# Convolution, bucketed attention and expert layer on one core: five mixed iterations in place of six, and narrower moving operands for three products

## What was changed

Three products (rotation, attention output, fc2) lose the repeats in their moving operand: 32, 72 and 64 columns are streamed where 128, 144 and 128 were. The mixed iterations are five. In each but the first of them, fc1 and fc2 of group c stand ahead of the first burst, interleaved with rotation, queries and keys of b; the routing of the same group c stands between the bursts, interleaved with the scores of b, and its scatter begins there. Stage d is left only in iteration 5, which routes both group 2 and group 3. The bursts have 4 and 5, 5 and 5, 5 and 5, 5 and 5, and 2 and 30 tiles; the rounds keep their sizes.

```diff
+BURST_TILES = [(4, 5), (5, 5), (5, 5), (5, 5), (2, 8)]
 # SyncE and mix(), all engines
-    for i in range(MIX, NG + 3):
+    for i in range(MIX, NG + 2):
         groups = stages(i)
+        if i > MIX:
+            groups.pop("d", None)
 # GpSimd, iteration(): no scatter 5..15 of d in the last ramp iteration; mixed_iteration():
                 if i == MIX:
                     run(c, residual)
+                    scatter(MIX - 4, 5, 3)
                     run(d, rstd3)
+                    scatter(MIX - 4, 8, 2)
                     run(c, rstd2)
-                run(a, group_rstd)
+                    run(a, group_rstd)
+                    scatter(MIX - 4, 10, 6)
+                    run(b, unit_sum)
+                else:
+                    run(a, group_rstd)
+                    if i == MIX + 1:
+                        scatter(MIX - 2, 8, 8)
...
-                run(d, row_destinations)
-                run(d, scatter, 0, 8 if i < NG + 2 else 16)
+                if i == MIX:
+                    run(d, row_destinations)
+                    run(d, scatter, 0, 8)
+                else:
+                    run(c, row_destinations)
+                    run(c, scatter, 0, 6 if i < NG + 1 else 16)
                 burst(i, 1, in_second)          # the rest of c's scatter within it
 # TensorE
-                    last = mm(bk5[:, j * M:j * M + WIDE]..., n1t[:, j * P:(j + 1) * P], often, start=True, stop=True)
+                    last = mm(bk5[:, j * M:(j + 1) * M], n1t[:, j * P:(j + 1) * P], rot_aug[:, :], start=True, stop=True)
...
-                                  vblk[:, m, ch, :].unsqueeze(1).broadcast_to([P, 2, C + HEADS]),
+                        last = mm(bk5[:, at:at + C + HEADS], prob_t[:, p % 2, 2 * bp + ch, :], vblk[:, m, ch, :],
...
-                            last = mm(y_of(c)[:, j:j + n, :], ..., fc2_s[:, a, :].unsqueeze(1).broadcast_to([P, n, C]),
+                            last = mm(y_of(c)[:, j, :], hid[:, a, par, q * P:(q + 1) * P], fc2_s[:, a, :],
 # TensorE, mixed_iteration(), i > MIX (in iteration 5: attend, turn_n1, rotate, queries 0 of b, then
 # turn_wtok of d, router, turn_n2, fc1 and fc2 of c, all ahead of the first burst)
-                    run(d, turn_wtok)
+                    run(c, turn_n2)
                     turn_results(BURSTS[i - 1, 1][1] - 1)
                     run(b, turn_n1, 0)
-                run(b, turn_n1, 1)
-                run(d, router)
-                run(b, rotate)
...
+                    run(b, turn_n1, 1)
+                    run(c, fc1, 0)
+                    run(b, rotate)
+                    run(a, pair_means)
+                    run(b, queries, 0)
+                    run(c, fc1, 1)
+                    run(b, queries, 1)
+                    run(a, pair_variances)
+                    run(b, bucket_sums)
+                    run(c, fc2, 0)
+                    run(b, turn_pooled)
+                    run(c, fc2, 1)
+                    run(b, keys)
+                    turn_rows(BURSTS[i, 0][0])
+                    run(b, values)
                 burst(i, 0)
                 run(b, scores, 0)
                 turn_results(BURSTS[i, 0][1] - 1)
+                run(d, places)
+                run(c, turn_wtok)
                 run(b, scores, 1)
+                run(c, router)
...
-                run(c, fc1, 0)
                 run(b, attend, 0)
                 run(b, attend, 1)
                 run(b, turn_prob, 2)
                 run(b, turn_prob, 3)
-                run(c, fc1, 1)
+                run(c, places)
                 run(b, attend, 2)
                 run(b, attend, 3)
                 turn_rows(BURSTS[i, 1][0])
-                run(c, fc2)
                 burst(i, 1)
 # VectorE, mixed_iteration(), between the bursts
                 run(b, centre_scores, 0)
+                run(c, centre_logits)
                 run(b, centre_scores, 1)
                 run(b, centre_scores, 2)
+                run(c, first_pick)
                 run(b, centre_scores, 3)
-                run(d, row_places)
-                if i == NG + 2:
-                    run(d, schedule)
+                run(c, second_pick)
+                run(b, attended, 0)
                 run(a, centre1)
-                run(b, attended, 0)
+                run(c, row_places)
+                if i == NG + 1:
+                    run(c, schedule)
                 run(b, attended, 1)
-                run(c, centre3)                 # now ahead of the first burst
                 burst(i, 1, in_second)
...
-    for i in range(MIX, NG + 3):
-        n = ROUND_TILES[i - MIX + FIRST_ROUND]
-        half = 2 if i == NG + 2 else n // 2
-        last = i == NG + 2
-        table[i, 0] = (t, t + half)
-        table[i, 1] = (t + half, NT if last else t + n)
-        t += n
+    for i, (one, two) in zip(range(MIX, NG + 2), BURST_TILES):
+        table[i, 0] = (t, t + one)
+        table[i, 1] = (t + one, NT if i == NG + 1 else t + one + two)
+        t += one + two
```

More of the change, by code:

```diff
@@ L552, in burst @@
                 for t in range(first, end):
-                    if t > first:
-                        scatter_results(t - 1)
+                    if t > first + 1:
+                        scatter_results(t - 2)
                     between(t - first)
+                scatter_results(end - 2)
                 scatter_results(end - 1)
@@ L566, in iteration @@
                 run(d, scatter, 0, 5)
-                if last:
-                    run(d, scatter, 5, 11)
-                else:
+                if not last:
                     run(c, rstd3)
                 run(a, token_sum)
-                run(a, unit_sum)
+                if not last:
+                    run(a, unit_sum)
             def mixed_iteration(i, a=None, b=None, c=None, d=None):
@@ L576, in mixed_iteration @@
                     run(c, residual)
+                    scatter(MIX - 4, 5, 3)
                     run(d, rstd3)
+                    scatter(MIX - 4, 8, 2)
                     run(c, rstd2)
-                run(a, group_rstd)
+                    run(a, group_rstd)
[5 more added lines that the diff above has]
+                        scatter(MIX - 2, 8, 8)
                 def in_first(k):
-                    pass
+                    if k == 0:
+                        run(c, rstd3)
                 def in_second(k):
@@ L586, in in_second @@
                         run(a, token_rstd)
-                        run(c, rstd3)
                     if k == 1:
                         run(b, rstd2)
-                    if i < NG + 2:
-                        run(d, scatter, 8 + 2 * k, 2 if k < 4 else 0)
-                    if k == 3:
                         run(b, residual)
+                    if i == MIX:
+                        if k < 2:
+                            run(d, scatter, 8 + 4 * k, 4)
+                        if k == 2:
+                            run(c, row_destinations)
+                        if k == 2 or k == 3:
+                            run(c, scatter, 4 * k - 8, 4)
+                    elif i < NG + 1 and k < 4:
+                        run(c, scatter, 6 + 3 * k if k < 2 else 8 + 2 * k, 3 if k < 2 else 2)
+                    if k == 2:
                         run(a, token_sum)
@@ L726, in attend @@
                         at = (2 * (p % 2) + bp) * (C + HEADS)
-                        last = mm(bk5[:, at:at + 2 * (C + HEADS)].rearrange("p (r c) -> p r c", r=2),
-                                  prob_t[:, p % 2, 2 * bp + ch, :],
-                                  vblk[:, m, ch, :].unsqueeze(1).broadcast_to([P, 2, C + HEADS]),
+                        last = mm(bk5[:, at:at + C + HEADS], prob_t[:, p % 2, 2 * bp + ch, :], vblk[:, m, ch, :],
                                   start=ch == 0, stop=ch == 1)
@@ L744, in fc1 @@
                 if a == 0:
-                    wait(pe, pos_read, c)
+                    wait(pe, pos_read, c - 1 if c + 2 == MIX else c)
+                    if c + 2 > MIX:
+                        pe.wait_ge(ysum_ready, 2 * BURSTS[c + 1, 1][1])
                 for par in range(2):
@@ L751, in fc1, with fc2 @@
                         .then_inc(fc1_ready, 1)
-            def fc2(c):
+            def fc2(c, h):
                 pe.wait_ge(hid_ready, 4 * c + 4)
-                for q in range(NJ // 2):
+                for q in range(2 * h, 2 * h + 2):
                     for par in range(2):
                         j = 2 * q + par
-                        n = min(2, NJ - j)
                         for a in range(2):
-                            last = mm(y_of(c)[:, j:j + n, :], hid[:, a, par, q * P:(q + 1) * P],
-                                      fc2_s[:, a, :].unsqueeze(1).broadcast_to([P, n, C]),
+                            last = mm(y_of(c)[:, j, :], hid[:, a, par, q * P:(q + 1) * P], fc2_s[:, a, :],
                                       start=a == 0, stop=a == 1)
-                last.then_inc(y_ready, 1)
+                if h == 1:
```

(177 more changed lines are left out.)

3 lines of the change are left out of this document (removed).

## The computation

```
x = x + conv(group_norm(x));  t = tokens(x)
# attention block, on layer_norm(t)
x_   = layer_norm(t');  q = x_ @ q_w
bkt  = argmax([x_ @ rot, -(x_ @ rot)])              # 4 hashes x 8 buckets
pooled = mean of x_ over each bucket                # 32 rows for each image
k, v = split(pooled @ kv_w)
x2 = t' + softmax(q k^T * scale, masked) v
t  = t + x2 + gelu(layer_norm(x2) @ fc1 + b) @ fc2 + b2
# expert layer, on layer_norm(t)
p  = softmax(w @ router.T);  gates = top 2 of p, rescaled
t  = t + sum_e gates[e] * (silu(w @ w1[e].T) * (w @ w3[e].T)) @ w2[e].T
```

## Where the time went without the edit

| | |
|---|---|
| median of three runs | 840.74 us |
| profiled execution, its own time | 841.85 us |
| its span in the trace | 840.0 us |
| mean granted TensorE clock | 0.865 of full speed |
| busy: PE / PE weight loads / DVE | 650.4 / 485.5 / 472.5 us |
| busy: ACT / POOL | 371.7 / 368.6 us |
| PE's share of the chain that ended last | 49% |

### Profiler output for the unedited kernel

How to read it: one execution, slowest core, us unless ns; L and a number is a source line. 1 busy time by engine, 2 the same in 40 slices (tenths; PEclk the granted TensorE clock), 3 DMA queues, 4 the chain that set the end, 5 groups by cost and what they waited for, 6 DMA issues and landing times.

```text
span 840.0 us, 14175 instructions
## 1 busy us (share of the span) xinstructions
PE 650.4 (77%) x4582; PEld 485.5 (58%) x4582; DVE 472.5 (56%) x1206; ACT 371.7 (44%) x715; POOL 368.6 (44%) x378
## 2 busy tenths in 40 slices
PE   2587989780889868987899778947893886999960
PEld 2465868560668646775577556735572554777740
DVE  2355678681275855676576645644371753566545
ACT  1144546450365536544655454524442442554530
POOL 2213144767025581557255625371545372443450
PEclk9676969595599998999799978987796997999995
DMA  2000000113132223401430144014413474555418
GB/s 82 0 14 13 1 14 13 33 64 97 47 102 89 73 79 99 126 27 54 149 122 25 58 151 123 23 58 145 136 51 95 128 194 132 151 171 165 151 40 300
DMA packets 46618, 75.51 MB, mean 90 GB/s; under 512 B 7488, under 2 KB 30048, under 8 KB 46544
## 3 DMA queue, kind: packets, MB, share of 16 engines
q1 hardware_dynamic: 35600, 57.67, 22.9%
q0 software_dynamic: 8640, 12.74, 4.6%
q10 hardware_dynamic: 2304, 4.20, 1.3%
HBM read 58.56 MB, written 16.47 MB: 89 GB/s over the span
## 4 chain that ended last, share of the span: by engine, by line
PE 49%; DVE 14%; issue 13%; POOL 12%; DMA 5%; ACT 4%; SPq 2%; POOLq 0%; ACTq 0%; DVEq 0%
PE bk L845 18%; PE bk L858 8%; POOL expert_rows L536 5%; PE bk L727 3%; PE bk L760 3%; DVE units L1476 2%; POOL expert_results L544 2%; PE bk L701 2%; PE bk L636 2%; PE bk L801 2%; PE bk L750 2%; PE bk L865 2%; DMA srow<-expert_results 2%; POOL rr L491 1%; DMA xin<-expert_rows 1%
## 5 line engine op out<-in xcount | busy, mean ns | idle before, releaser
L544 POOL DMA_INDIRECT expert_results<-yout,xin x142 | 142.1, 1001 | 230.4 <-DVE yout L1487 199.9
L845 PE MATMUL bk<-xs,wbuf 64*128 64x256 f32 x1704 | 216.0, 402 | 17.7 <-ACT xs L1070 9.8
L1476 DVE TENSOR_TENSOR units<-bk,silu 128x512 f32<-128x512 f32 x213 | 142.7, 688 | 128.7 <-ACT silu L1081 126.1
L845 PEld LDWEIGHTS bk<-xs,wbuf 64*128 64x128 f32 x1704 | 170.3, 197 | 59.0 <-issue 25.4
L1081 ACT ACTIVATE silu<-bk 128x512 f32<-128x512 f32 x213 | 126.0, 597 | 106.3 <-PE bk L845 106.2
L536 POOL DMA_INDIRECT expert_rows<-srow,pos x128 | 127.4, 995 | 58.1 <-issue 36.4
L858 PE MATMUL bk<-units,wbuf 128*64 128x256 f32 x852 | 108.9, 391 | 3.6 <-DVE yout L1487 3.6
L858 PEld LDWEIGHTS bk<-units,wbuf 128*64 128x64 f32 x852 | 55.3, 137 | 37.1 <-issue 12.3
L1075 ACT ACTIVATE ysb<-bk 128x256 f32<-128x256 f32 x71 | 27.3, 384 | 94.2 <-PE bk L858 94.2
L801 PE MATMUL bk<-const,xin 128*128 128x128 f32 x142 | 32.6, 314 | 46.4 <-DMA xin<-expert_rows 42.7
L491 POOL TENSOR_TENSOR rr<-vare,c_mhalf 128x16 f32<-128x16 f32 x8 | 24.6, 3075 | 82.8 <-DVE vare L1269 82.8
(11 more groups left out here) (192 smaller groups left out, 984.7 us busy)
## 6 DMA issues: line engine op xcount, KB each, us to landing
wbuf<-in_weights SPq DMA_DIRECT2D x71, 576.0 KB, 3.9
xin<-expert_rows SPq DMA_DIRECT2D x71, 130.0 KB, 3.3
expert_results<-yout,xin POOLq DMA_INDIRECT x142, 3.1
xg<-in_x SPq DMA_DIRECT2D x8, 256.0 KB, 2.8
expert_rows<-srow,pos POOLq DMA_INDIRECT x128, 2.4
srow<-expert_results SPq DMA_DIRECT2D x8, 256.0 KB, 5.3
srow<-expert_results ACTq DMA_DIRECT2D x8, 256.0 KB, 6.2
out<-hid ACTq DMA_DIRECT2D x8, 256.0 KB, 5.5
```

The lines of the kernel that those rows point to most:

```text
L544: g.indirect_dma_start(results[:, :], bass.IndirectOffsetOnAxis(ap=xin[:, t % X_SLOTS, h, ROW - 1:ROW].bitcast(U32), axis=0), yout[:, t % ...
L845: last = mm(bank[:, ch * MT:(ch + 1) * MT], wbuf[part, t % W_SLOTS, at:at + P], xs[part, t % 2, :], start=True, stop=True)
L1476: tt(units[:, t % 2, q, :], h3_ps[q], silu[:, q, :], ALU.mult).then_inc(unit_ready, 1)
```

## Timing with the edit

Change in run time: -4.2%.

The changed kernel takes 805.2 us (median of four runs, 803.88 to 805.79) where the kernel before took 840.05 us (838.23 to 843.68) beside it: a ratio of 0.9578, 95% interval 0.9542 to 0.9613. It is 35 us faster; 60 were forecast, and the time lies at the upper end of the range, 760 to 806. The profiled execution's own time is 805.79 us, its span 803.7 us.

The account below looks back on a forecast made before the run. TensorE was taken to set the time from iteration 5 on, interrupted by the hand-over between iterations. The sum was 841 - 38 - 12 - 12 - 6 - 5 + 13 = 781 us, range 760 to 806.

Parts of the forecast that it names:

- the hand-over between iterations: First tile of a round waits for the previously routed group's scatter; 38 of TensorE's 42.7 us wait expected to go.
- Something stays for the last round: Part of the 42.7 us wait for scattered rows was expected to remain, before the last round.
- The wait for the routed tokens in iteration 5: GpSimd scatters less ahead of the tokens and TensorE has attention work meanwhile; 12 of 20.4 us expected to go.
- the two bursts fewer: Two burst ends fewer in the changed kernel, expected to give about 6 us.
- the half-speed restarts: TensorE's slow clock behind idle time, estimated at some 2.5 us each; 12 us expected to go with the idle time.
- the narrower operands give little: Rotation, attention output and fc2: weight loads stay, so narrowing all three products was counted as only 5 us saved.
- VectorE's price of 13 us between the bursts: VectorE gets two picks there, place counts stand on TensorE before the last attention products; 13 us lost over five iterations.

## Afterwards

### Why the prediction was right about the way and short of the size

Two effects make the result. The new order alone, with the operands left wide, took 793.54 us against 841.78: a gain of 48 us (ratio 0.9431). The narrow operands alone, in the old order, took 853.85 us: a loss of 12 us (ratio 1.0125). Together they give the measured 805.2 us, and with the new order in place the narrow operands again cost 12 us (805.2 against 793.54). The main cause of the gain is that tiles no longer wait for rows that are still being scattered: this wait, taken by itself out of the kernel before, was worth 33 us.

- **The main cause of the gain, the hand-over between iterations, was named rightly.** The prediction said that tiles waited for rows still being scattered, and counted 38 us for it, 5 more than it was worth. TensorE's wait for rows fell from 42.7 to 8.3 us. Taking that wait alone out of the old order, by reading other rows, brought 841.78 to 808.35 us. In the new order the same edit changed nothing (806.06 us against 805.2), so nothing of this wait is left; the remaining 8.3 us are SyncE's wait for the padding rows before the last round. "Something stays for the last round" was right, but its owner was misread: of the 42.7 us, 10.8 were this wait for padding already in the kernel before, and only the other 32 were a wait for scattered rows.
- **The wait for the routed tokens in iteration 5** was to shrink by 12 of 20.4 us; it fell to 1.6. The first tile's expert products still start at 224.7 us where they started at 227.3, as fc1 and fc2 of a group now stand ahead of them and run there at half speed (0.50 from 196 to 225 us); with the new order and wide operands they start at 219.5 us. What this step is worth was not run by itself. It, the two bursts fewer and GpSimd's scatter of result rows, which the change puts one tile later, are among the 15 us by which the new order with wide operands beats the old order without the row wait.
- **The clock was to give back 12 us, and gave none in the changed kernel.** The step said that the half-speed restarts go with the idle time. The clock records, which know only full and half speed, show 227 us of half speed before and 230 after, busy or idle. With the row wait alone taken out of the old order it is 190 us. With the new order and wide operands it is 155 us, and TensorE is busy for 637.1 us against 650.4 before: there a gain of about that size is to be seen. The narrow operands took it away.
- **The step that failed in its sign was "the narrower operands give little", counted as 5 us saved.** They cost 12 us, and this difference of 17 us is the largest part of the 24 us by which the kernel is above the forecast. That they save little held: at the full clock, 32 attention products took 4.0 us where they took 4.5, and 32 fc2 products 3.7 in both. The Trainium skill, TensorE: Matmul & The Clock Gate, LDWEIGHTS, says that a weight load's time goes by its columns, not its rows. As to the rows the trace of the kernel before agrees: loads of 128 columns took a median of 192 ns with rotation's 65 rows and 190 ns with attention output's 128. Yet the loads for the transposes of the tile rows, also 128 rows and 128 columns, took 142 ns there, so the columns are not all that counts. What was left out is what the columns did for the clock. With them gone, the stretch between two bursts of the old order took 33.4 us at clock 0.65 where it had taken 26.0 at 0.87, and the one from iteration 5 to 6 of the new order 26.5 us at 0.69 where it takes 20.1 at 1.00 with wide operands. fc2 rose from 31.3 to 40.2 us in all, and only to 34.5 in the new order with wide operands. The Trainium skill, TensorE: Matmul & The Clock Gate, What's actually happening, has the clock throttled by default and released by recent activity. The runs fit this as far as they go: in either order the two kernels differ only in the streamed columns, and the one with the repeats, which looked like waste, had less half-speed time, 227 against 296 us in the old order and 155 against 230 in the new. Why the clock follows the columns is not shown.
- **VectorE's price of 13 us between the bursts** did not come there in the iterations at full clock. That stretch shrank from 24.8 us in iteration 6 of the old order to 21 us in iteration 7 of the new, as fc1 and fc2 had left it, and TensorE is idle in it for 1.3 us where it was for 0.9. A price came elsewhere: from the first tile to the last, TensorE's waits for VectorE add up to 24.9 us before, 30.9 in the changed kernel and 36.7 in the new order with wide operands. The largest of them is the wait of the expert products for the units that VectorE gates (one product times the silu of the other) inside the bursts, 7.5, 13.1 and 18.1 us; a single wait for the counts of a group's rows, in the last iteration, is 5.3. So 6 to 12 us of the 13 may have come, inside the bursts for the most part. What these waits cost was not tested.

Which of the three narrowed products costs the clock most was not tried.

### What to carry to other kernels

Before you cut streamed columns, look at whether the cut shortens the product at all at the full clock, and at what clock the product runs. Here it saved almost nothing at full speed and cost the clock, so time it apart from the rest of a change. When stages share a loop, look at which transfer the first piece of each round waits for; here a producer moved one iteration earlier removed the wait, and with wide operands much of the half-speed time with it. A wait that names a buffer may belong to another step of the queue that loads it: change the data and see whether the wait stays.

### What the runs showed of the hardware that was not expected

TensorE went to half speed with hardly any idle time: from 511 to 544.4 us of the old order with narrow operands it was busy for 31.23 of 33.4 us and had a mean clock of 0.65, on 72-column attention and 64-column fc2 products among others. It stayed at half speed from 521.0 to 548.3 us while it was busy without a gap, and rose 3.9 us after the next burst's expert products had begun; with wide operands the clock fell at the same place and rose after 6.8 us, during the attention products. In the new order with narrow operands it fell at 310.5 us, soon after the 32-column rotation products, with TensorE busy; with 128 columns the clock held there. Half-speed time in the whole run rose from 227 to 296 us by the narrowing alone, and in the new order it fell from 230 to 155 us by undoing it. TensorE's busy time went with it, 650.4 to 676.5 us and 666.2 to 637.1 us, with the kernel that streams more columns the less busy one each time.
